# A ViT block with routed experts on one core: the first loads cut into two groups, the gates' weights scaled in the last two images

### What does this kernel compute?

```python
h = concat(cls_tok, tok_cls, patches(x) @ W_lin.T + b_lin)        # 64 x 198 x 192
h = h + attention(layernorm(h))                                   # 12 heads
z = layernorm(h)                                                  # 12672 tokens
pe = softmax(posembed @ pos_w + pos_b)                            # 16 x 192
y = silu(z @ sg_w) * (z @ su_w) @ sd_w
for i in range(16):
    f = z * pe[i] @ gate_w + gate_b                               # 192 features of each token
    weight, idx = top_k(f, 96)
    part = take_along_axis(z, idx) * softmax(weight)
    y = y + silu(part @ eg_w[i]) * (part @ eu_w[i]) @ ed_w[i]
out = h + silu((layernorm(y) * ln_g + ln_b) @ m1_w + m1_b) @ m2_w + m2_b
```

### Which lines change?

The loads are cut into two lists. The first has the weights of the image stage and of the setup; the two images are issued behind it, and then the second list, which counts on a semaphore of its own. The 32 scalings of the gates and the two of m1 leave the setup: VectorE issues half of the gates within image 62 and the other half with m1 within image 63, each between the last score step and the normalising of the attention's output. TensorE waits for the second semaphore and for the gates behind the last image, and ScalarE where it begins the token stage.

```diff
--- before.py
+++ after.py
@@ -139,23 +139,27 @@
         peT = sb("peT", [DC, 2, E])
 
         loads = [
-            (ident[:, :], a["ident"]), (spread[:, :, :].rearrange("p g c -> p (g c)"), a["spread"]),
+            (ident[:, :], a["ident"]), (sel[:, :], a["sel"]),
+            (w_patch[:, :, :], a["w_patch"]), (rows3[0:1, :], a["cls_tok"]),
+            (rows3[1:2, :], a["tok_cls"]), (rows3[2:3, :], a["tok_b"]),
+            (posT[:, :, :], a["posT"]), (posw[:, :, :], a["pos_w"]), (posb[:, :], a["pos_b"]),
+            (m1[:, :, :], a["m1_w"]), (mb[:, 0, :], a["m1_b"]), (mb[:, 1, :], a["m2_b"]),
+            (lngb[:, 0, :], a["ln_g"]), (lngb[:, 1, :], a["ln_b"]),
+            (w_qk[:, :, :, :, :], a["w_qk"]), (b_qk[:, :, :], a["b_qk"]), (w_v[0:DC, :, :], a["w_v"]),
+            (w_o[0:DC, :, :], a["w_o"]), (w_v[DC:DC + 1, 0, :], a["b_v"]), (w_o[DC:DC + 1, 0, :], a["b_o"]),
+        ]
+        later_loads = [
+            (gatew[:, :, :], a["gate_w"]),
+            (spread[:, :, :].rearrange("p g c -> p (g c)"), a["spread"]),
             (spread_l[:, :, :, :].rearrange("p a q c -> p (a q c)"), a["spread_l"]),
             (gsel[:, :, :].rearrange("p a m -> p (a m)"), a["gsel"]), (hrow[:, :], a["hrow"]),
-            (sel[:, :], a["sel"]),
-            (w_patch[:, :, :], a["w_patch"]), (rows3[0:1, :], a["cls_tok"]),
-            (rows3[1:2, :], a["tok_cls"]), (rows3[2:3, :], a["tok_b"]),
-            (w_qk[:, :, :, :, :], a["w_qk"]), (b_qk[:, :, :], a["b_qk"]), (w_v[0:DC, :, :], a["w_v"]),
-            (w_o[0:DC, :, :], a["w_o"]), (w_v[DC:DC + 1, 0, :], a["b_v"]), (w_o[DC:DC + 1, 0, :], a["b_o"]),
-            (gatew[:, :, :], a["gate_w"]),
             (egu[:, :, 0:D], a["eg_w"]), (egu[:, :, D:2 * D], a["eu_w"]),
             (edn[:, 0, :, :], a["ed_w"][:, 0, :, :]), (edn[:, 1, :, :], a["ed_w"][:, 1, :, :]),
             (sgu[:, :, :, 0:D], a["sg_w"]), (sgu[:, :, :, D:2 * D], a["su_w"]),
-            (sdn[:, :, :, :], a["sd_w"]), (m1[:, :, :], a["m1_w"]), (m2[:, :, :], a["m2_w"]),
-            (mb[:, 0, :], a["m1_b"]), (mb[:, 1, :], a["m2_b"]),
-            (lngb[:, 0, :], a["ln_g"]), (lngb[:, 1, :], a["ln_b"]),
-            (posT[:, :, :], a["posT"]), (posw[:, :, :], a["pos_w"]), (posb[:, :], a["pos_b"]),
+            (sdn[:, :, :, :], a["sd_w"]), (m2[:, :, :], a["m2_w"]),
         ] + [(gates[DC:DC + 1, 0, i, :], a["gate_b"]) for i in range(E)]
+        s_we = sem("expert_weights_loaded")
+        W_EXPERTS = 16 * len(later_loads)
         s_w = sem("weights_loaded")
         W_ALL = 16 * len(loads)
 
@@ -361,6 +365,8 @@
 
             load_image(0, 0)
             load_image(1, 1)
+            for dst, src in later_loads:
+                sp.dma_start(dst, src).then_inc(s_we, 16)
 
             def step_image(n, par, last):
                 if not last:
@@ -607,6 +613,8 @@
             image(IMAGES - 2, 0, IMAGES // 2 - 1, 1)
             image(IMAGES - 1, 1, IMAGES // 2 - 1, 0)
             pe.wait_ge(sa_out, IMAGES)
+            pe.wait_ge(s_we, W_EXPERTS)
+            pe.wait_ge(s_gw, 2)
 
 
             def turn(no, src):
@@ -1046,7 +1054,8 @@
                 if q == 1 and head:
                     gated(w, 2, D)
 
-            act.wait_ge(s_gw, 1)
+            act.wait_ge(s_we, W_EXPERTS)
+            act.wait_ge(s_gw, 2)
             turned(0, xT)
             gate(0, 0)
             gate(1, 1)
@@ -1287,15 +1296,22 @@
             ve.tensor_scalar(pe_sb[:, :], pe_sb[:, :], pe_st[:, 3:4], None, ALU.mult).then_inc(s_pn, 1)
             dve.wait_ge(s_pt, 1)
             link(ve.tensor_copy(peT[:, :, :].rearrange("p c e -> p (c e)"), banks[2][0:DC, 0:2 * E]))
-
-            for i in range(E):
-                for c in range(2):
-                    link(ve.tensor_scalar(gates[0:DC, c, i, :], gatew[:, c, :], peT[:, c, i:i + 1], None, ALU.mult))
             dve.wait_ge(s_lb, 1)
             link(ve.tensor_copy(mb[:, 0, :], banks[1][0:1, 0:D]))
-            for c in range(2):
-                link(ve.tensor_scalar(m1[:, c, :], m1[:, c, :], lngb[:, 0, c:c + 1], None, ALU.mult))
             dve.sem_inc(s_gw, 1)
+
+            def make_gates(half):
+
+                if half == 0:
+                    dve.wait_ge(s_we, W_EXPERTS)
+                for i in range(half * E // 2, (half + 1) * E // 2):
+                    for c in range(2):
+                        link(ve.tensor_scalar(gates[0:DC, c, i, :], gatew[:, c, :], peT[:, c, i:i + 1], None,
+                                              ALU.mult))
+                if half:
+                    for c in range(2):
+                        link(ve.tensor_scalar(m1[:, c, :], m1[:, c, :], lngb[:, 0, c:c + 1], None, ALU.mult))
+                    dve.sem_inc(s_gw, 1)
 
             def hidden_stats(n, par):
 
@@ -1311,7 +1327,7 @@
                     ve.tensor_scalar(a_x[:, j, :], h_sb[:, par, j, :], a_mv[:, j, 0:1], a_rs[:, j, :],
                                      ALU.subtract, ALU.mult).then_inc(sa_x, 1)
 
-            def image(n, par, more=True):
+            def image(n, par, more=True, gates_half=None):
                 new_chain()
 
                 def copy_q(g):
@@ -1349,6 +1365,8 @@
                 if more:
                     hidden_stats(n + 1, 1 - par)
                     hidden_norm(n + 1, 1 - par)
+                if gates_half is not None:
+                    make_gates(gates_half)
                 for j in range(2):
                     dve.wait_ge(sa_ob, n * 2 + (j + 1))
                     ov = banks[4 + j][0:HALF, 0:HEADS * 32].rearrange("p (h w) -> p h w", w=32)
@@ -1367,8 +1385,8 @@
             with dve.Fori(0, IMAGES // 2 - 1) as m:
                 image(m * 2, 0)
                 image(m * 2 + 1, 1)
-            image(IMAGES - 2, 0)
-            image(IMAGES - 1, 1, more=False)
+            image(IMAGES - 2, 0, gates_half=0)
+            image(IMAGES - 1, 1, more=False, gates_half=1)
 
 
             def tile_stats(t):
```

### What did one profiled run look like?

One profiled execution on the slowest core, in us unless ns is written; L12 is line 12 of the kernel. 1 busy time (PEld: TensorE's weight loads), 2 busy tenths in 40 slices (PEclk: granted clock), 3 DMA queues, 4 the chain that ended last, 5 costly groups with the idle time before them and its releaser, 6 DMA issues. The chain is left out here.

```text
span 19002.1 us, 547330 instructions
## 1 busy us (share of the span) xinstructions
PE 16032.2 (84%) x137424; PEld 8801.7 (46%) x137424; DVE 17770.0 (94%) x94300; ACT 14299.8 (75%) x35770; POOL 9774.8 (51%) x18251
## 2 busy tenths in 40 slices
PE   8998888888888888888888888888888888888888
PEld 6776444444444444444444444444444444444444
DVE  4445999999999999999999999999999999999998
ACT  2223888787888888888788878788888888888787
POOL 0000555555555555555555555555555555555555
PEclk9998899898989988999899889888998889999888
DMA  1000000000000000000000000000000000000000
GB/s 45 27 29 21 4 5 5 5 5 5 5 5 5 5 5 5 5 5 5 5 5 5 5 5 5 5 5 5 5 5 5 5 5 5 5 5 5 5 5 4
DMA packets 520084, 142.24 MB, mean 7 GB/s; under 512 B 439995, under 2 KB 507926, under 8 KB 516694
## 3 DMA queue, kind: packets, MB, share of 16 engines
q1 hardware_dynamic: 516886, 106.31, 2.9%
HBM read 76.98 MB, written 29.20 MB: 6 GB/s over the span
## 5 line engine op out<-in xcount | busy, mean ns | idle before, releaser
L942 ACT ACTIVATE space<-bank,hrow 128x384 f32<-128x384 f32 x12672 | 7108.9, 582 | 338.1 <-PE bank L646 258.1
L1400 DVE FIND_INDEX8 idx<-vals,left 128x8 uint16<-128x192 f32 x17424 | 5924.5, 353 | 0.0
L1397 DVE MAX8 vals<-left 128x8 f32<-128x192 f32 x17424 | 5321.8, 347 | 0.0
L1404 DVE MATCH_REPLACE8 left<-vals,left 128x192 f32<-128x192 f32 x15840 | 5313.7, 344 | 0.0
L646 PE MATMUL bank<-ab,spread 128*128 128x192 f16 x25344 | 4501.7, 267 | 829.1 <-ACT space L942 739.2
L1130 POOL TENSOR_TENSOR space<-space,mask 128x384 f32<-128x384 f32 x3168 | 2890.4, 912 | 2397.8 <-ACT space L948 2397.7
L646 PEld LDWEIGHTS bank<-ab,spread 128*128 128x128 f16 x25344 | 1959.6, 101 | 4158.8 <-ACT space L942 1681.7
L657 PE MATMUL zbank<-space,xbd 128*32 128x192 f32 x50688 | 3728.0, 369 | 0.3 <-ACT space L942 0.3
L938 ACT ACTIVATE mask<-bank,hrow 128x384 bf16<-128x384 f32 x3168 | 1849.3, 584 | 1744.1 <-PE bank L641 1744.0
L641 PE MATMUL bank<-low,spread_l 128*128 128x192 f16 x12672 | 1795.8, 271 | 1366.9 <-ACT low L929 1207.4
L641 PEld LDWEIGHTS bank<-low,spread_l 128*128 128x128 f16 x12672 | 1094.3, 104 | 2203.4 <-ACT space L942 1706.4
(11 more groups left out here) (167 smaller groups left out, 23012.5 us busy)
## 6 DMA issues: line engine op xcount, KB each, us to landing
space<-in_x SPq DMA_DIRECT2D x64, 594.0 KB, 4.2
xbd<-xn_scratch SPq DMA_DIRECT2D x1584, 6.0 KB, 1.7
h_scratch<-hout SPq DMA_DIRECT2D x64, 148.5 KB
ht<-h_scratch SPq DMA_DIRECT2D x99, 96.0 KB, 1.9
xn_scratch<-xn SPq DMA_DIRECT2D x99, 96.0 KB, 1.7
hres<-h_scratch SPq DMA_DIRECT2D x99, 96.0 KB, 1.9
out<-ot SPq DMA_DIRECT2D x99, 96.0 KB, 1.7
edn<-in_ed_w SPq DMA_DIRECT2D x2, 1152.0 KB
```

Of the source, the lines that this page charges most:

```text
L942: af(onehot[:, j, :], src, ACT.Relu, bias=hrow[:, 0:1]).then_inc(s_oh, 1)
L1397: ve.max(v[e], src[e]).then_inc(dch, 1)
L1400: ins = ve.max_index(idx[:, par, e, 8 * r:8 * r + 8], v[e], src[e])
L1404: ve.match_replace(left[:, e, :], v[e], src[e], LOW).then_inc(dch, 1)
```

### How long did it take before?

| | before |
|---|---|
| time, median of 3 runs | 19022.26 us (19000.29 to 19025.63) |
| profiled execution | 19003.94 us, span 19002.1 us |
| busy VectorE (DVE) | 17770.0 us, 94% |
| busy TensorE (PE) | 16032.2 us, 84% |
| busy ScalarE (ACT) | 14299.8 us, 75% |
| busy GpSimd (POOL) | 9774.8 us, 51% |
| mean granted TensorE clock | 0.901 |

### What was expected?

The prediction took TensorE to bound the image stage and VectorE the token stage, about nine tenths of the span. A 43.7 us earlier start less 4.0 us in image 62 gave 39.7 us: 18,983 us, range 18,957 to 19,007.

### Faster or slower?

The kernel needs nearly the same time, 0.2% less.

The changed kernel takes 18972.01 us (median of 22 runs, 18953.62 to 19014.83), the kernel before 19009.74 us (22 runs): a ratio of 0.998, with an interval of 0.9974 to 0.9986. That is 37.7 us less, 27 to 49 us by the interval. The profiled executions alone would say 24 us (spans of 18978.0 and 19002.1 us), because the one of after is slower than its median and the one of before faster than its own.

What follows compares the result with a forecast made beforehand.

Steps and rivals of the forecast that it cites:

- The wait for the weights: Start of image stage: first-group weights all landed at 12 us instead of 43.9 us, so TensorE's wait shrinks by 31.9 us.
- The scalings at the start: Before the first patch product: moving the scalings of the gates (11.17 us) and m1 (0.67 us) away gains 11.8 us.
- The expert weights under image 0: Image 0: their transfers counted nothing; holding up image 2 or instruction fetch could lose 5 to 10 us, leaving 30 to 35.
- The scalings in image 62: Image stage's end: 5.6 us of scalings against 1.62 us VectorE idle time cost TensorE 4.0 us; image 63's 6.3 us free.
- The token stage: About nine tenths of the span, after the image stage: nothing in it becomes shorter, it only begins earlier.
- a worse order of its waits: Token stage: less favourable waits lose 0.5%, about 85 us, giving 19,068 us; chance of a slower kernel 0.03.
- The sum: Whole kernel: 43.7 - 4.0 = 39.7 us gained, 0.21%, near the 0.2% bound; chances 0.50 faster, 0.47 within 0.2%.

### Why was the prediction right, and the term that it missed?

**The main cause.** The time fell from 19009.74 to 18972.01 us (ratio 0.998, interval 0.9974 to 0.9986) because the image stage begins 44.3 us earlier: the first patch product moved from 62.05 to 17.73 us. Most of it is the order of the loads. With the loads alone cut in two, and the scalings left at the start, the first patch product came at 30.56 us, and the kernel took 18982.28 us against 19016.22 us (0.9984, interval 0.9975 to 0.9993). With the scalings alone moved to images 62 and 63, and all loads in one list as before, it came at 48.41 us, and the kernel took 19006.05 us (0.9997, interval 0.9988 to 1.0006), which can't be told from the kernel before. Of the 13.6 us that its first patch product came earlier, 11.9 us are the scalings, and 1.7 us a first product that came earlier with the same list of loads.

**The wait for the weights.** The prediction let all weights of the first list land at 12 us, from an issue of about 0.43 us for each load, and so the wait shrink by 31.9 us. The 3.4 us that it left from the last issue to the landing were an estimate with no row behind them. TensorE's first product starts at 11.46 us, 32.4 us earlier, 3.4 us behind the last issue at 8.02 us.

**The scalings at the start.** It counted all of their 11.8 us, since TensorE waited for the gates before its first patch product. From the first product to the first patch product it was 18.2 us before and 6.3 us with the scalings moved: 11.9 us. They were not hidden beside loads, for with the loads alone cut in two the 11.18 us of scalings stood ahead of the patch product again.

**The expert weights under image 0.** It counted nothing for them, and named 5 to 10 us as the risk. From the first patch product to the store of image 0 it took 42.79 us before and 42.76 us after, and TensorE had no product for 3.36 us in both, so the risk did not come about in these profiles.

**The scalings in image 62.** It worked out 5.6 us of scalings against 1.62 us of idle time, a loss of 4.0 us; TensorE's wait for VectorE's output grew from 0.58 to 4.46 us, by 3.9 us. With four scalings in each of the last eight images that wait was 0.65 us. In image 63 it counted nothing, as 6.3 us fit into 9.64 us; VectorE still waited for 3.46 us there.

**What it missed.** The sum had no term for TensorE's clock. From the store of image 61 to the first token statistic the changed kernel took 68.36 us against 58.67 us before: 9.7 us were given back and not 4.0 us. The wait is 3.9 us of it. The other 5.8 us are the same products taking longer, 54.46 us of TensorE's busy time against 48.71 us, at a mean granted clock of 0.73 against 0.81. Half of these lie right behind the wait: behind the 4.46 us without a product the granted clock was 0.50, the level of 1.2 GHz, from about 1753 to 1759 us, and the next products took 0.90, 2.88 and 2.71 us in place of 0.54, 1.55 and 1.50 us, 2.9 us more. As the images up to 61 took 1.4 us less, 36.0 of the 44.3 us are left at the first token statistic.

The Trainium skill, in "TensorE: Matmul & The Clock Gate" under "Part 1: The HAM clock gate", says that an idle array falls to half its clock and that activity releases it. The 0.50 behind this idle time agrees. The mean of 0.71 in 1733 to 1740 us is a fall without an idle array: TensorE was busy for all 7.00 us before and for 6.88 us of these 7.00 us. There the measurement decides.

The low clock can't be put wholly to the scalings' account. With the loads alone cut in two, and no scaling in image 62, the granted clock was 0.50 in that image from 1762 to 1770.5 us too, without any such wait. Over the last two images, TensorE's busy time was above the 48.71 us of before by 5.8 and 3.8 us in the two kernels with the wait (the changed one, and the one with only the scalings moved), and by 4.9 and 3.0 us in the two variants without it (only the loads cut in two, and the scalings spread over eight images). So the low clock comes without the wait too, and the kernel before, with 0.81, may have had a lucky profile. Whether the wait adds to it stays open, with one profile of each kernel.

**The token stage.** It was taken to be unchanged, only begun earlier; a worse order of its waits, at some 85 us, was named as the risk. From the first token statistic to the end, the profiles of the two kernels and of the three variants (loads alone, late scalings alone, scalings spread over eight images) lie between 17170.9 and 17184.5 us; the changed kernel is the highest and the kernel with the scalings spread, which has the same start, the lowest. With one profile of each, this looks like scatter of the same size as the smaller terms here; that it is no lasting fall to a worse order is argued from the medians, whose 37.7 us agree with the 36.0 us at the first token statistic. The 11.9 us between the two kernels in this stage are also why the two profiled executions differ by 24.1 us where the medians differ by 37.7 us.

**The sum.** It came to 39.7 us, 18,983 us; 18972.01 us and a gain of 37.7 us were measured. The base of the forecast was a median of three runs, 19022.26 us, and 22 runs give 19009.74 us, so the time was off by 11 us and the gain by 2 us. That the gain came out so near is in part luck, as its interval runs from 27 to 49 us and the sum left out the 5.8 us of longer products. The gain lies so near to 0.2% that the interval, 0.14% to 0.26%, holds both sides of this bound, which the prediction drew between faster and the same.

### What carries over to other kernels?

Where one semaphore counts all loads, read from the trace when the first engine starts, and which of the loads it really needs: here the first 1.8 of 8.6 MB of weights let the work begin 32.4 us earlier, and the rest came in beside image 0 with TensorE's idle time unchanged at 3.36 us. Setup work that was moved off the start was free here only as far as the idle time at its new place held it: lay it out in pieces no longer than that idle time (1.36 us in front of a wait that then still lasted 0.41 us, against 5.56 us that made TensorE wait 4.46 us). For a gain of a few tens of microseconds in 19 ms, measure marks inside one trace, such as the first patch product and the first token statistic, beside the medians of many runs, and split the time between two marks into TensorE's busy and idle time: the idle time told the kernels with the wait (13.9 us) from those without (9.5 to 10.0 us), where the mark alone was blurred by the clock.

### What did the runs show of the hardware?

TensorE's granted clock falls to 0.50 for some microseconds at a time in this image stage even while TensorE is nearly always busy: the mean granted clock was 0.94 over images 0 to 60 of both kernels, with TensorE busy for 96% of the time. In all five profiles images of 26.0, 27.5 and 28.5 us from store to store take turns. Three of the kernel before, of the same work, show why: at a mean granted clock of 1.00, 0.94 and 0.88 TensorE was busy for 25.00, 26.54 and 27.57 us, and idle for 0.96 us in each. Which image gets the low clock differs between the profiles, and with it what the last two images take.

At the start the granted clock reads 1.00, but twelve patch products took 4.08 us and the next twelve 2.19 us in the changed kernel, 4.10 and 2.19 us before. The first ones ran at about half the speed, behind a start of 11.46 and 43.89 us without a product and a short setup, while no low clock is on record there.

VectorE's records in the profile of the changed kernel were about 82 ns longer each than in the profiles of the kernel before and of the three variants (MAX8 429 against 347 ns), while its busy time was the same to within 2 us.
